# Attention stage: four buffers for turned heads, and the values product one step later

**Profile.** The page is one execution under the profiler, slowest core; times in us unless marked ns, Lnnn a source line. Parts: engine busy times, 40 slices in busy tenths (PEclk is TensorE's granted clock), DMA queues, the critical chain, the costliest instruction groups (busy, mean ns, idle before and its releaser), DMA issues. The chain is left out here.

```text
span 2176.8 us, 31568 instructions
## 1 busy us (share of the span) xinstructions
PE 1938.1 (89%) x11368; PEld 1610.3 (74%) x11368; DVE 1497.7 (69%) x2213; ACT 1023.6 (47%) x1667; POOL 686.0 (32%) x574
## 2 busy tenths in 40 slices
PE   6989998998999998998999998678897989898997
PEld 5667887887887887887887877556675666676665
DVE  5658877978978877887788793477765555545453
ACT  2445555645656555555456462111104545445353
POOL 3013333423333343333333343100002443434341
PEclk9889999999999999999999997779998999999999
DMA  4001111111011111111111012300001000000000
GB/s 144 8 25 42 32 40 44 30 50 39 25 50 45 29 40 44 30 45 40 29 49 44 25 30 80 129 0 1 0 1 34 1 1 11 2 11 1 8 3 10
DMA packets 89667, 69.33 MB, mean 32 GB/s; under 512 B 5376, under 2 KB 86432, under 8 KB 89248
## 3 DMA queue, kind: packets, MB, share of 16 engines
q1 hardware_dynamic: 89536, 67.43, 10.9%
HBM read 65.06 MB, written 2.36 MB: 31 GB/s over the span
## 5 line engine op out<-in xcount | busy, mean ns | idle before, releaser
L800 DVE SCALAR_TENSOR_TENSOR conv<-piece,w,conv 128x1022 f32<-128x1022 f32 (+2 forms) x480 | 613.6, 1278 | 62.9 <-ACT conv L715 48.7
L77 PE MATMUL piece<-xnT_hi,w_hi 128*128 128x512 f32 x768 | 326.8, 426 | 5.0 <-DVE conv L800 4.1
L79 PE MATMUL piece<-xnT_hi,w_lo 128*128 128x512 f32 x768 | 309.2, 403 | 0.0
L78 PE MATMUL piece<-xnT_lo,w_hi 128*128 128x512 f32 x768 | 308.3, 401 | 0.0
L960 POOL TENSOR_TENSOR rs<-rs,minus_half 128x8 f32<-128x8 f32 x64 | 105.1, 1642 | 587.3 <-DVE rs L876 587.3
L1824 DVE TENSOR_REDUCE at_nm<-at_S 128x1 f32<-128x128 f32 (+3 forms) x256 | 122.4, 488 | 214.9 <-PE at_S L1614 214.6
L715 ACT ACTIVATE conv<-piece,w 128x1024 f32<-128x1024 f32 x160 | 177.4, 1109 | 179.6 <-PE piece L79 179.5
L1742 ACT ACTIVATE at_P<-at_S,at_nm 128x128 f32<-128x128 f32 (+3 forms) x256 | 136.3, 532 | 179.6 <-DVE at_nm L1824 178.5
L726 ACT ACTIVATE conv<-conv 128x1024 f32<-128x1024 f32 x160 | 168.7, 1054 | 38.8 <-DVE conv L800 38.0
L77 PEld LDWEIGHTS piece<-xnT_hi,w_hi 128*128 128x128 f32 x768 | 148.7, 194 | 36.6 <-issue 6.9
L79 PEld LDWEIGHTS piece<-xnT_hi,w_lo 128*128 128x128 f32 x768 | 148.1, 193 | 36.2
(11 more groups left out here) (254 smaller groups left out, 4117.7 us busy)
## 6 DMA issues: line engine op xcount, KB each, us to landing
L<-cs_rows SPq DMA_DIRECT2D x64, 512.0 KB, 5.1
w<-in_w_pack SPq DMA_DIRECT2D x16, 778.0 KB, 4.4
conv<-in_x SPq DMA_DIRECT2D x8, 512.0 KB, 7.1
conv<-in_d_w SPq DMA_DIRECT2D x2, 1024.0 KB
wo<-in_w_out SPq DMA_DIRECT2D x8, 256.0 KB, 4.7
mi_ew<-in_expert_w SPq DMA_DIRECT2D x1, 2048.0 KB
conv<-in_woT SPq DMA_DIRECT2D x1, 2048.0 KB, 15.9
out<-acc SPq DMA_DIRECT2D x4, 512.0 KB, 3.0
```

The lines of the kernel that those rows point to most:

```text
L77: pe.matmul(out, w[0], x[0], start=first, stop=False)
L78: pe.matmul(out, w[0], x[1], start=False, stop=False)
L79: return pe.matmul(out, w[1], x[0], start=False, stop=last)
L800: dve.scalar_tensor_tensor(dst, piece[slot][:, :, 0:T - k], tap_w(u, ch, TAPS - 1 - k), dst, ALU.mult, ALU.add)\
```

**Starting point.**

| what | value |
|---|---|
| time, median of 3 runs | 2178.07 us (2168.68 to 2178.56) |
| the profiled execution's own time | 2178.94 us |
| its span in the profile | 2176.8 us |
| TensorE matmuls busy | 1938.1 us (89%) |
| VectorE busy | 1497.7 us (69%) |
| ScalarE busy | 1023.6 us (47%) |
| GpSimd busy | 686.0 us (32%) |
| mean granted TensorE clock | 0.958 of full speed |
| attention stage | about 1635 us to 2177 us of the span |

**Reference program.**

```python
# L1 attention, cut
scores = jnp.einsum('bqhd,bkhd->bhqk', q, k) * scale
scores = jnp.where(causal[None, None], scores, -jnp.inf)
probs = jax.nn.softmax(scores, axis=-1)
out = jnp.einsum('bhqk,bkhv->bqhv', probs, v).reshape(bs, seq_len, H * VDIM)
s = out @ wo.T
# the end of the layer
g = _silu(_L1_ffn_ref(xn, ...))
x = x + s * g
```

**Patch.**

`PT` grows from two buffers to four, so that a head has its own until two pairs later, and the copies into it wait for the pair before last. `APPLY` goes from 11 to 12: the values product is now the first work of TensorE one step later, ahead of the queries, scores, turn and spread of that step. The new buffers need room: `g1` shrinks from four tiles to two, so the gate product and the sum with the input are made for one half of a row at a time inside `gated`, and `finish` is gone; `rcw` moves into the memory of `wqs`. The layout inside a turned buffer is the same as before.

```diff
-    APPLY, BROADCAST, OUTPUT = 11, 12, (6, 7, 9, 10)
+    APPLY, BROADCAST, OUTPUT = 12, 12, (6, 7, 9, 10)
...
-        g1 = m.x[:, 0:CH, :]
+        g1 = m.x[:, 0:2, :]
...
-        PT = [m.x[:, CH:, :].rearrange("p t d -> p (t d)")[:, 0:TURNED], wq.rearrange("p h x -> p (h x)")[:, 0:TURNED]]
+        left = m.x.rearrange("p t (h x) -> p (t h) x", x=128)
+        PT = [left[:, 4:17, :], left[:, 17:30, :], wq[:, 0:13, :], sb("at_PT", [128, 13, 128])]
...
-        rcw, rcT = sb("at_rcw", [128, CH, 2, KVR]), sb("at_rcT", [128, T])
+        rcw = wqs[:, 0:CH, :].rearrange("p i (h r) -> p i h r", h=2)
+        rcT = wqs[:, CH:, :].rearrange("p i x -> p (i x)")
...
-                        mm = pe.matmul(psO[hh * KVR:(hh + 1) * KVR, j * 128:T], vin[:, j, :], turned_keys(PT[hh], j),
+                        mm = pe.matmul(psO[hh * KVR:(hh + 1) * KVR, j * 128:T], vin[:, j, :], turned_keys(PT[2 * (pr % 2) + hh], j),
...
-                    if h >= 2 or prior:
-                        act.wait_ge(s.at_pv, b * APAIRS + h // 2)
-                    act.activation(turned_rows(PT[h % 2], i), ...)
+                    if h >= 4 or prior:
+                        act.wait_ge(s.at_pv, b * APAIRS + h // 2 - 1)
+                    act.activation(turned_rows(PT[h % 4], i), ...)
... (the same in VectorE's copy of the last block)
-                dve.tensor_tensor(g1[:, 2 * half:2 * half + 2, :], psO[:, :].rearrange("p (c d) -> p c d", d=D),
-                                  m.moe[:, bass.ds((b - 1) * CH + 2 * half, 2), :], ALU.mult).then_inc(s.at_sg, 1)
-
-            def finish(b):
-                tiles = bass.ds((b - 1) * CH, CH)
-                dve.wait_ge(s.at_sg, 2 * b)
+                tiles = bass.ds((b - 1) * CH + 2 * half, 2)
+                dve.tensor_tensor(g1[:, :, :], psO[:, :].rearrange("p (c d) -> p c d", d=D), m.moe[:, tiles, :], ALU.mult)\
+                    .then_inc(s.at_sg, 1)
+                dve.wait_ge(s.at_sg, 2 * (b - 1) + half + 1)
                 dve.tensor_tensor(m.acc[:, tiles, :], g1[:, :, :], m.acc[:, tiles, :], ALU.add).then_inc(s.at_fin, 1)
-                dve.wait_ge(s.at_fin, b)
+                dve.wait_ge(s.at_fin, 2 * (b - 1) + half + 1)
...
-                if prior and n == OUTPUT[-1] + 1:
-                    finish(b)
```

More of the change, by code:

```diff
@@ L1484, in attention @@
     UNITS = AH * CH
-    APPLY, BROADCAST, OUTPUT = 11, 12, (6, 7, 9, 10)
+    APPLY, BROADCAST, OUTPUT = 12, 12, (6, 7, 9, 10)
     TAIL = OUTPUT[-1] + 2
-    KEYROW = 3 * 128
     with ExitStack() as ctx:
@@ L1509, in attention @@
         PR = [sb(f"at_P{i}", [128, T]) for i in range(4)]
-        TURNED = (KEYROW + 128) * CH - 128
-        PT = [m.x[:, CH:, :].rearrange("p t d -> p (t d)")[:, 0:TURNED], wq.rearrange("p h x -> p (h x)")[:, 0:TURNED]]
+        left = m.x.rearrange("p t (h x) -> p (t h) x", x=128)
+        PT = [left[:, 4:17, :], left[:, 17:30, :], wq[:, 0:13, :], sb("at_PT", [128, 13, 128])]
         nm, sm, rc = (sb(f"at_{n}", [128, 2, 2, CH]) for n in ("nm", "sm", "rc"))
-        rcw, rcT = sb("at_rcw", [128, CH, 2, KVR]), sb("at_rcT", [128, T])
+        rcw = wqs[:, 0:CH, :].rearrange("p i (h r) -> p i h r", h=2)
+        rcT = wqs[:, CH:, :].rearrange("p i x -> p (i x)")
         one = sb("at_one", [128, CH])
@@ L1544, in turned_rows @@
         def turned_rows(t, i):
-            return t[:, 128 * i:128 * i + KEYROW * (i + 1)].rearrange("p (j x) -> p j x", x=KEYROW)[:, :, 0:128]
+            return t[:, i:4 * i + 1:3, :]
         def turned_keys(t, j):
-            return t[:, KEYROW * j + 128 * j:KEYROW * j + 128 * CH]
+            return t[:, 4 * j:3 * j + CH, :].rearrange("p i x -> p (i x)")
         @block.sync
@@ L1563, in _ @@
             for b in range(B):
-                sp.wait_ge(s.at_fin, b + 1)
+                sp.wait_ge(s.at_fin, 2 * b + 2)
                 sp.dma_start(out[b], m.acc[:, b * CH:(b + 1) * CH, :]).then_inc(s.at_stored, 16)
@@ L1734, in step @@
                     act.wait_ge(s.at_turned, b * UNITS + g + 1)
-                    if h >= 2 or prior:
-                        act.wait_ge(s.at_pv, b * APAIRS + h // 2)
-                    act.activation(turned_rows(PT[h % 2], i), psT[g % 2][:, 0:(i + 1) * 128].rearrange("p (j x) -> p j x", x=128), ACT.Copy)\
+                    if h >= 4 or prior:
+                        act.wait_ge(s.at_pv, b * APAIRS + h // 2 - 1)
+                    act.activation(turned_rows(PT[h % 4], i), psT[g % 2][:, 0:(i + 1) * 128].rearrange("p (j x) -> p j x", x=128), ACT.Copy)\
                         .then_inc(s.at_evA, 1)
@@ L1816, in step @@
                     dve.wait_ge(s.at_turned, b * UNITS + g + 1)
-                    if h >= 2 or prior:
-                        dve.wait_ge(s.at_pv, b * APAIRS + h // 2)
-                    dve.tensor_copy(turned_rows(PT[h % 2], CH - 1), psT[g % 2][:, :].rearrange("p (j x) -> p j x", x=128))\
+                    if h >= 4 or prior:
+                        dve.wait_ge(s.at_pv, b * APAIRS + h // 2 - 1)
+                    dve.tensor_copy(turned_rows(PT[h % 4], CH - 1), psT[g % 2][:, :].rearrange("p (j x) -> p j x", x=128))\
                         .then_inc(s.at_evD, 1)
```

**Effect.** The kernel now needs 1.0% less time.

| | before | after |
|---|---|---|
| time, median of 7 runs | 2178.07 us (2168.68 to 2180.84) | 2155.45 us (2142.01 to 2162.23) |
| ratio, 95% interval | | 0.990 (0.9878 to 0.9922) |
| profiled execution, its span | 2178.94 us, 2176.8 us | 2142.01 us, 2140.0 us |
| first rotation of the queries to the end of the span | 520.6 us | 498.4 us |
| from one values product to the next, inside a batch row | 13.49 us | 12.89 us |

The kernel became 22.6 us faster. The two profiles differ by more, 36.8 us, but 14.6 us of that lie ahead of the attention: its first rotation starts at 1656.21 us before and at 1641.60 us after, in code that the change leaves alone, at a granted clock of 0.95 and 0.96. The profiled execution is also the fastest of the seven. The attention itself shows 22.2 us, and the comparison goes by it.

The account below looks back on a forecast made before the run. TensorE was taken to set attention's pace, busy 51.34 of 58 us. The terms summed as 2178.1 - 24.4 - 2.9 - 0.6 = 2150 us, with a range of 2139 to 2162 us.

Parts of the forecast that it names:

- The main cause: Attention, ahead of the values product: TensorE idles 1.20 us behind VectorE's late copy, 35.8 us over 28 products; scores go first.
- each of the 28 holes so shrinks by 0.87 us, 24.4 us together: Ahead of the values product: a last block's scores, 0.87 us from first start to the turn, fill each hole; 24.4 us.
- about 0.33 us: At the turn of the product's step: its PSUM buffer awaits the same late copy, for what is left of 1.20 us.
- The waits on the gate product: Three places where the values product waits for the gate product to free its PSUM bank: all covered, 2.9 us gained.
- The output sum in halves takes about 0.6 us off the end: End of the kernel: summing the output in halves saves about 0.6 us, an estimate.
- VectorE's extra half sums fall where TensorE has the output product to do: VectorE's added half sums: they run while TensorE does the output product; no term in the sum.
- ScalarE is not the limit, and I count nothing for it: ScalarE's first copy of a new head: no longer waits for the values product, but counted as no gain.
- The rival, a lower clock for a denser TensorE: Attention: clock 0.90 instead of 1.00 adds 50 us, kernel 2200 us; chance of slower by over 0.5% 0.04.

**Why the prediction was right in its cause and too large in one term.**

The prediction was 2150 us, 28 us faster; measured were 2155.45 us, 22.6 us faster (interval of the ratio 0.9878 to 0.9922, which is 17 to 27 us).

**The main cause, as predicted.** TensorE sets the pace of the attention, and in every pair of heads it stood idle for 1.20 us ahead of the values product, because VectorE copies the last turned block of a head late, behind a row maximum and two products of the rotation. With the product one step later, the scores that do not need this copy fill the hole. The place of the product alone, with two buffers, gave a ratio of 0.992 and 12.89 us a pair; the full change gave 0.990 and the same 12.89 us. Four buffers and the sum in halves with the product left in its old step gave 0.9986 and 13.50 us, against 13.49 us before. That the copy made the hole is shown from the other side: one VectorE operation of 0.68 us moved behind the copy, in the kernel before, cut the hole from 1.20 to 0.60 us and the kernel to 2158.29 us, and in the changed kernel it took away a turn's wait of 0.47 us and brought 2136.55 us.

**The step that missed in size: "each of the 28 holes so shrinks by 0.87 us, 24.4 us together".** The pair went from 13.49 to 12.89 us, 0.60 us, and the 28 steps from product to product inside the rows gave 17.8 us. The sum took the idle time that the profile prints and the length of the scores, and left two things out:

- In its new place the product starts 0.33 us behind the first start of the turn ahead of it (1947.18 to 1947.51). In the old order what followed that turn, the queries, started 0.14 us behind it (1975.95 to 1976.09). That is 0.19 us. It is not what a wait leaves behind: with the copy early and no wait at the turn it was 0.34 us and 0.32 us.
- From the start of the row maximum to the end of the wait it took 2.37 us (1944.81 to 1947.18) instead of 2.32 us (1970.45 to 1972.77), 0.05 us.

The two lines of the kernel before that this rests on:

```profile
1970.45 0.42 DVE L1824 TENSOR_REDUCE at_nm<-at_S 128x1 f32<-128x256 f32 x1 [0.37 <-PE at_S L1614]
...
1976.09 0.48 PE L77 MATMUL at_Q<-at_qin_hi,at_wq_hi 128*128 128x512 f32 x1
```

0.87 - 0.19 - 0.05 is 0.63 us; the rest of the pair came out 0.03 us longer. The prediction also said that the turn would wait for "about 0.33 us", 1.20 less 0.87. The profile prints 0.47 us, and counted in starts it waited 0.62 us: it started 1.49 us behind the scores (1945.69 to 1947.18), where 0.87 us is what they need. The printed idle starts only where the matmul before it ends, and so leaves out part of a hole. In starts the old hole was 1.47 us (1971.30 to 1972.77), not 1.20 us; the scores start 0.04 us behind the turn before them, and 1.47 - 0.04 - 0.87 + 0.05 is 0.61 us.

The Trainium skill, in "TensorE: Matmul & The Clock Gate", section "Step-by-step: what each phase is for", says that the drain of one matmul overlaps the fill of the next when they follow each other at once. The trace agrees: 0.04 us from the turn's start to that of the scores, beside a printed length of 0.28 us.

**The waits on the gate product, "2.9 us": right.** They are gone. Where the granted clock was 1.00, the step from the last product of one row to the first of the next took 27.24 and 27.25 us before and 26.25 and 26.16 us after. That is 1.0 us less each time, some 3 us for the three. In the two profiles the three steps together differ by more, 84.4 us before and 80.0 us after, because in each kernel one of them met a lower clock: the last one before took 29.93 us, and the first one after 27.62 us. These are windows over the last of them, first before, then after, and one over the start of the first of them after (length, busy of the five engines, granted clock, DMA):

```profile
2030.00:2060.00 30.00, 28.86 (x145) 22.19 (x145) 9.70 (x20) 8.69 (x27) 7.38 (x6) 0.89 0.00 1
```

```profile
2003.00:2029.00 26.00, 25.44 (x146) 20.91 (x145) 9.68 (x20) 8.81 (x28) 6.34 (x6) 1.00 0.00 1
1756.00:1760.00 4.00, 4.00 (x18) 1.58 (x18) 0.81 (x2) 2.30 (x7) 1.75 (x2) 0.59 0.00 0
```

With four buffers and the product in its old step this last step took 27.14 us at 1.00, so the clock made some 2.7 us of the 29.93 us. It made 1.4 us of the 27.62 us. The 4.4 us of the profiles are 3.1 us of the change and 1.3 us of clock.

**"The output sum in halves takes about 0.6 us off the end": near.** From the last product to the end of the span it was 24.88 us and is 24.43 us, 0.45 us.

**"VectorE's extra half sums fall where TensorE has the output product to do": right.** With the sum in halves, four buffers and the product in its old step, the step from one row to the next took 27.24, 27.25 and 27.14 us, no longer than the 27.24 us before.

**A term that was not there.** The first product of all starts one step later, 20.73 us behind the first rotation instead of 20.27 us, and this costs 0.46 us. With it the trace closes: 17.8 + 4.4 + 0.45 - 0.46 is 22.2 us, by which the attention became shorter.

**"ScalarE is not the limit, and I count nothing for it": right for the pair.** ScalarE's wait of 1.34 us for the product is gone with four buffers, and grows to 1.74 us when the product is moved with two; the pair is 12.89 us either way. But the two buffers more are not for nothing once the product is moved. Without them ScalarE is so late that, once in each of the first three rows, GpSimd's subtraction runs at the same time as VectorE's split of the next row's keys; the split takes 1.66 us instead of 0.69 us, and TensorE waits 0.99 us, 3.0 us in all. In the third row, at a granted clock of 1.00 in both, the last step from product to product took 15.68 us with two buffers and 14.73 us with four. That the buffers and not the halves take the wait away is read from the two traces: VectorE's sum over a whole row starts 35 to 37 us behind the wait. It was not tried apart. The two attentions as a whole differ by 3.3 us in the profiles (481.0 and 477.7 us), and part of that is clock, which fell at different places in the two.

**The rival, a lower clock for a denser TensorE: fell.** In a steady stretch TensorE went from 89% to 93% busy at a granted clock of 1.00 in both. Over the whole attention the granted clock was 0.97 before and 0.98 after.

The Trainium skill, in "Perfetto Trace Analysis", section "Optimization Strategy", says that the same bubble coming again and again on the engine that should be full can mean too few buffers. Here the runs do not bear this out: with four buffers and the product in its old step the bubble of 1.20 us is unchanged. The advice ahead of it on that page, to find which instruction releases the wait and make that one end sooner, is what these runs bear out: one operation moved behind the copy did it.

**What to carry to other kernels.**

A hole that comes again in every period can be closed from either side: give the waiting engine work that does not need the late result, or take work off the queue of the engine that makes it; here each brought 0.6 us a pair, and both together 1.2 us. Before adding buffers, ask whether the wait is for room or for a result; here it ended 0.1 us behind a copy, and taking work from in front of that copy shortened it. Buffers that bring nothing in the steady pair can still count at a place where two other engines would otherwise meet, as at the end of a row here. And size such a move in start-to-start times over the whole piece that is reordered, since printed idle and printed lengths leave out the overlap of matmuls; then look for who else waits for what is moved, as the queries did for the cosine product.

**What the runs showed of the hardware that was not expected.**

- The values product starts 0.32 to 0.34 us behind the first start of a turn of two blocks, waited for or not, while the queries start 0.14 to 0.17 us behind the same turn. Why was not looked into.
- VectorE's operations on 128 x 512 elements are printed with 0.68 us and follow each other every 0.60 us. The Trainium skill, in "Perfetto Trace Analysis", section "Optimizing Scalar/DVE Operations", says that a profiled length holds a part, the write's acknowledgement, that overlaps with the next instruction; the trace agrees, with 0.68 us beside 0.60 us. What taking one off the path gives back is the 0.60 us: the pair fell by 0.59 us.
- VectorE and GpSimd slowed each other when their subtractions on 128 x 512 elements ran at once. Where GpSimd's had started 0.3 to 0.5 us earlier, VectorE's split took 1.65 to 1.66 us; elsewhere it took 0.69 us. Where VectorE's had started first (0.16 us, in the kernel before), it kept its 0.69 us and GpSimd's took 1.67 us, where it takes 1.28 us alone.
- In the changed kernel the granted clock was 0.59 from 1756 to 1760 us, right behind a wait of 1.99 us of TensorE, and in the kernel before it was 0.50, the level of 1.2 GHz, from 2030 to 2034 us, behind one of 2.88 us. It did not fall each time: behind a wait of 2.17 us at the same place in a later row of the changed kernel, and behind one of 2.90 us in the first row of the kernel before, it stayed at 1.00.
